# Reordering cross products, gate products and the last V transposes in a chunked delta-rule solve

**Profile.** The page is one execution under the profiler, slowest core; times in us unless marked ns, Lnnn a source line. Parts: engine busy times, 40 slices in busy tenths (PEclk is TensorE's granted clock), DMA queues, the critical chain, the costliest instruction groups (busy, mean ns, idle before and its releaser), DMA issues.

```text
span 866.6 us, 15467 instructions
## 1 busy us (share of the span) xinstructions
PE 773.1 (89%) x5688; PEld 451.1 (52%) x5688; DVE 581.9 (67%) x1404; ACT 470.5 (54%) x1078; POOL 381.0 (44%) x415
## 2 busy tenths in 40 slices
PE   2989258998978999997899997899789999999998
PEld 1455146755636665645675654765234444444443
DVE  4888977858885878795787788567864544444400
ACT  3757625664784765676666389477753333333300
POOL 2376948567794455667364569122330000000000
PEclk9979779998999999898999899999989999999999
DMA  6501120150003023003014000055882422312011
GB/s 202 202 14 36 24 69 30 48 144 6 30 12 107 10 99 97 1 1 119 7 48 128 26 1 26 11 184 136 180 214 73 119 64 73 85 49 73 25 61 36
DMA packets 59937, 62.21 MB, mean 72 GB/s; under 512 B 30392, under 2 KB 45101, under 8 KB 59863
## 3 DMA queue, kind: packets, MB, share of 16 engines
q1 hardware_dynamic: 53526, 44.97, 18.3%
q0 software_dynamic: 4224, 13.11, 5.1%
q10 hardware_dynamic: 2112, 3.15, 1.1%
HBM read 33.69 MB, written 19.73 MB: 62 GB/s over the span
## 4 chain that ended last, share of the span: by engine, by line
PE 61%; DVE 13%; POOL 10%; issue 6%; SPq 5%; DMA 3%; ACT 2%; POOLq 0%; ACTq 0%; DVEq 0%
PE bank L645 14%; PE pd L1962 6%; PE pd L1963 6%; PE pd L1964 6%; SPq L423 5%; PE bank L731 3%; DVE cv L1042 2%; PE bank L805 2%; PE bank L722 2%; PE bank L857 2%; POOL cv L1629 2%; POOL rn L1610 1%; PE bank L833 1%; PE pg L1948 1%; DVE BA L1212 1%
## 5 line engine op out<-in xcount | busy, mean ns | idle before, releaser
L645 PE MATMUL bank<-x_parts,w 128*128 128x512 f16 x576 | 129.1, 382 | 1.5 <-DVE x_parts L999 1.5
L2032 DVE TENSOR_TENSOR hh<-sg,pu 128x512 f32<-128x512 f32 x64 | 44.0, 687 | 93.6 <-ACT sg L2001 91.8
L1914 POOL DMA_DIRECT2D yr<-y_attn x16 | 8.8, 553 | 191.8 <-DMA out<-yr 191.7
L645 PEld LDWEIGHTS bank<-x_parts,w 128*128 128x128 f16 x576 | 56.1, 98 | 68.6 <-issue 5.3
L645 PE MATMUL bank<-w,x_parts 128*128 128x384 f16 x384 | 75.1, 352 | 8.2 <-ACT V L1406 7.6
L2001 ACT ACTIVATE sg<-pg 128x512 f32<-128x512 f32 x64 | 38.0, 594 | 63.7 <-PE pg L1949 63.7
L645 PEld LDWEIGHTS bank<-w,x_parts 128*128 128x128 f16 x384 | 38.5, 105 | 38.4 <-issue 8.0
L1042 DVE SCALAR_TENSOR_TENSOR cv<-raw,taps,cv 128x512 f32<-128x512 f32 x72 | 53.5, 808 | 0.0
L1610 POOL TENSOR_TENSOR rn<-t,mhalf 128x6 f32<-128x6 f32 x16 | 22.8, 1423 | 69.3 <-DVE t L1205 69.3
L1962 PE MATMUL pd<-dw,it 128*128 128x512 f16 x128 | 49.2, 384 | 0.0
L1963 PE MATMUL pd<-dw,it 128*128 128x512 f16 x128 | 49.0, 383 | 0.0
(11 more groups left out here) (309 smaller groups left out, 2056.5 us busy)
## 6 DMA issues: line engine op xcount, KB each, us to landing
xb<-in_x SPq DMA_DIRECT2D x4, 1024.0 KB
xr<-in_x SPq DMA_DIRECT2D x16, 256.0 KB, 2.6
y_attn<-xr SPq DMA_DIRECT2D x16, 256.0 KB
down_rows<-inv SPq DMA_DIRECT2D x8, 512.0 KB, 5.4
yr<-y_attn POOLq DMA_DIRECT2D x16, 256.0 KB, 2.9
out<-yr SPq DMA_DIRECT2D x16, 256.0 KB, 2.0
xn_hi<-x_parts POOLq DMA_DIRECT2D x4, 512.0 KB
xn_lo<-x_parts POOLq DMA_DIRECT2D x4, 512.0 KB
```

The costliest lines, as they stand in the source:

```text
L645: ins = nc.tensor.matmul(out, a, b, start=first and i == 0, stop=last and i == 2)
L2032: v.tensor_tensor(hh[:, i % 2, :], sg[:, i % 2, :], pu[i % 2][:], ALU.mult).then_inc(h_ready, 1)
```

**Timings so far.**

| what | value |
|---|---|
| median of 3 runs | 863.6 us (861.71 to 864.16) |
| the profiled execution's own time | 868.16 us |
| its span | 866.6 us |
| PE busy | 773.1 us (89%), 5688 matmuls |
| DVE (VectorE) busy | 581.9 us (67%) |
| ACT (ScalarE) busy | 470.5 us (54%) |
| POOL (GpSimd) busy | 381.0 us (44%) |
| mean granted TensorE clock | 0.953 of full speed |
| chain of waits, by engine | PE 61%, DVE 13%, POOL 10%, issue 6%, SPq 5%, DMA 3%, ACT 2% |

**Reference program.**

```python
def _step(S, xs):
    qt, kt, vt, gt, bt = xs
    S = S * jnp.exp(gt)[..., None, None]
    pred = jnp.einsum('bhk,bhkv->bhv', kt, S)
    delta = (vt - pred) * bt[..., None]
    S = S + jnp.einsum('bhk,bhv->bhkv', kt, delta)
    return (S, jnp.einsum('bhk,bhkv->bhv', qt, S))
...
o = gated_delta_rule(q, k, v, g, beta)
gate = (hidden_states @ Wg).reshape(b, t, NUM_HEADS, HEAD_V)
o = o * jax.lax.rsqrt(jnp.mean(o * o, -1, keepdims=True) + EPS) * norm_weight
o = o * jax.nn.silu(gate)
return o.reshape(b, t, VALUE_DIM) @ Wo
...
x = x + _L0_attn_ref(xn, ...) + _L0_ffn_ref(xn, ...)
```

**Change tried.** In TensorE's list the products X of chunks 1 and 3 are issued ahead of the two gate products of their rounds; those of chunks 0 and 2 stay where they were. The last V transposes (number 5) move from ahead of round 4's products to behind them. In ScalarE's list the last V copy moves behind the last X2 copy. VectorE now waits for that V copy ahead of the first right sides of a supertile.

```diff
--- before.py
+++ after.py
@@ -739,21 +739,26 @@
                     ins = nc.tensor.transpose(ps[:, 128 * c:128 * c + 128], vTs[n % 5][:, CH * c:CH * c + CH], P.ident[:])
                 ins.then_inc(f, 1)
 
+            def crossed(s, k):
+
+                ps, f = claim(("X", k), s)
+                for h in range(NH):
+                    for even, odd in zip(EVEN, ODD):
+                        ins = nc.tensor.matmul(ps[odd, SUB * h:SUB * h + SUB], BA[even, 0, ch(k, h), odd],
+                                               Tc[even, ch(k, h), :], start=True, stop=True)
+                ins.then_inc(f, 1)
+
             def solve(s):
 
                 pe.wait_ge(t32_step, s.val(T32_STEPS, T32_STEPS - 1))
                 for k in range(NCH + 3):
                     if k in (1, 3):
+                        crossed(s, k)
                         gate_products(s, 2, k // 2)
-                    if 1 <= k < NV - 1:
+                    if 1 <= k < NV - 2:
                         v_transposes(s, k + 1)
-                    if k < NCH:
-                        ps, f = claim(("X", k), s)
-                        for h in range(NH):
-                            for even, odd in zip(EVEN, ODD):
-                                ins = nc.tensor.matmul(ps[odd, SUB * h:SUB * h + SUB], BA[even, 0, ch(k, h), odd],
-                                                       Tc[even, ch(k, h), :], start=True, stop=True)
-                        ins.then_inc(f, 1)
+                    if k in (0, 2):
+                        crossed(s, k)
                     c = k - 1
                     if 0 <= c < NCH:
                         if c == 0:
@@ -795,6 +800,8 @@
                                                    W[BOTTOM, ch(c2, h), BOTTOM], start=True, stop=True)
                             if h == NH - 1:
                                 ins.then_inc(f2, 1)
+                    if k == NV - 2:
+                        v_transposes(s, NV - 1)
 
             def state_products(s, c, name, which):
 
@@ -1172,6 +1179,8 @@
 
             def right_sides(s, c):
 
+                if c == 0:
+                    ready(dve, ("vtr", NV - 1), s)
                 for hf in range(2):
                     u = ("KS", c, hf)
                     filled(dve, u, s)
@@ -1497,12 +1506,14 @@
                 for c in range(NCH):
                     if c in (0, 2):
                         gates(s, 2, c // 2)
-                    v_tokens(s, c + 2)
+                    if c < NCH - 1:
+                        v_tokens(s, c + 2)
                     u = ("X2", c)
                     filled(act, u, s)
                     ps, d = out_of(u)
                     sc.activation(X2s[BOTTOM, c % 2, :, :], ps[BOTTOM, 0:64 * NH].rearrange("p (h c) -> p h c", h=NH),
                                   ACT.Copy).then_inc(d, 1)
+                v_tokens(s, NV - 1)
 
             def q_state(s, c):
                 for hf in range(2):
```

**Predicted.** It took each supertile's solve, a dependent round trip on the chain of waits, as the bound: 0.4 + 1.45, say 1.85 us, times four is 7.4 us, hence 856.2; with 0.8 us allowed, 857.0 us, range 853.8 to 861.5.

**Effect.** Faster: a run takes 0.71% less time than it did.

| what | before | after |
|---|---|---|
| median, 22 runs each | 863.16 us | 857.02 us |
| ratio, 95% interval | | 0.9929 (0.9909 to 0.9949) |
| span of the profiled execution | 866.6 us | 851.5 us |
| PE busy | 773.1 us (89%) | 768.6 us (90%) |
| DVE / ACT / POOL busy | 581.9 / 470.5 / 381.0 us | 578.3 / 470.6 / 381.3 us |

The change takes 0.71% off, 6.1 us (4.4 to 7.9 us by the interval). The two profiled executions lie 15.1 us apart, so they aren't the two medians: 4.5 us of that stands ahead of the first solve, where nothing is changed (VectorE's transpose of the first inverses starts at 109.67 us, before at 114.13). What follows therefore compares stretches of the solves, and takes the total from the timed runs.

A forecast was written before the change was run, and what follows sets the result against it.

The forecast's parts named there:

- The last V transposes: In each solve, ahead of chunk 3's Y and Z: no 1.09 us gate-copy wait, 4.17 us becomes 2.7, saving about 1.45 us.
- Cross product 1: Moved into TensorE's 3.65 us idle gap ahead of gate product (2,0), its 0.47 us saving about 0.4 net per supertile.
- Cross product 3: Stays on TensorE's path in each solve and merely lets VectorE copy earlier; no gain counted.
- Waits behind the solves: After each solve, other waits could swallow gains; 0.8 us allowed for this in the total.
- The way to slower: First right sides held by the last V copy's full 1.14 us every supertile, other gains vanishing: 868.2 us; slower by over 0.3%: 0.05.

**Why the prediction was right.**

It forecast 857.0 us and 857.02 was measured. The main cause is the one that it named: TensorE no longer waits for ScalarE's gate copy ahead of the last V transposes. With the last V transposes and the last V copy moved alone, and the cross products left in place, the back of each solve, from the second woven gate product to the U products, went from 13.90 to 12.70 us in all four supertiles, and the time to 0.9954 (0.9923 to 0.9984) of before; with the early cross products alone the time was 1.0031 (0.9996 to 1.0067). With only TensorE's half of the V move, ScalarE's copies left in their old order, the backs took the same 12.71 us. With only the gate copy moved ahead of an X2 copy in ScalarE's list, and the transposes left in front, the wait was gone too, and the back took 12.74 us in the two solves in which the clock stayed up.

Term by term:

- **The last V transposes, 1.45 us forecast for each solve.** Measured 1.20 alone, and 1.37 where cross product 3 is early as well (13.62 to 12.25 us). The mechanism was right: four copies of ScalarE in a row, 2.80 us in place of 4.17, became the limit. Alone, VectorE is the limit for the difference, since it still copies cross product 3 in that stretch. The copies of 384 columns averaged 486 ns. The Trainium skill (ScalarE: Activation LUTs, section "What ACT_TABLE_LOAD costs") gives 186 ns and 0.833 ns an element for an activation with immediate scale and bias, by estimate 506 ns; this trace agrees within 4%.
- **Cross product 1, 0.4 us forecast in all four solves.** The mechanism held in three of them and failed in the first. It was read from the third, where TensorE waits for a V copy and has a gap. In the first it waits for VectorE's inverses, the V copies are long done, and no gap follows: the product, at the lower clock, starts the gate product 0.64 us later, and its old place behind the gate product gives that back. From the first cross product to the second gate product it took 10.02 us there with the early product and 10.23 without, at a like clock: 0.21 us and not 0.4. In the later solves it is worth 0.54 us: from the first to the second gate product it took 8.15 us with this product between them and 7.61 with it in the gap, in two solves with a like stretch at the lower clock.
- **Cross product 3, forecast at nothing.** It takes 0.50 us ahead of the gate product, where the trace shows it alone, and leaves the back by only 0.28 us when nothing else is moved (13.90 to 13.62), because there it overlapped with the next products. That is a cost of about 0.2 us a solve. With the last V transposes moved it takes 0.45 off the back (12.70 to 12.25), which is the same sum counted in the other order.
- **Waits behind the solves, 0.8 us held back.** None show. From the first U products behind a solve to the first cross product of the next solve it took 116.05, 112.37 and 112.79 us with the change, and 116.49, 113.61 and 113.38 before.
- **The sum.** 4 x 1.37 + 3 x 0.54 + 0.21 - 4 x 0.22 is 6.4 us, an estimate from these rows, inside the measured 4.4 to 7.9. The prediction's 7.4 was 1.0 too high by it, and the 0.8 us that it held back for another reason covered most of that; that the median fell on the forecast to 0.1 us is luck.
- **The way to slower**, the first right sides held by the last V copy, did not come: in the third solve that copy ended at 407.18 us, and the right sides began at 408.05, behind the state products.

What stays open: the sizes of the single moves come from one profile of each kernel, and the totals can't tell the whole change (0.9929, 0.9909 to 0.9949) from one without the early cross product 1 (0.9961, 0.9930 to 0.9992), or from the one with the last V transposes and V copy moved alone (0.9954, 0.9923 to 0.9984).

**What to carry to other kernels.**

Where several engines work off fixed lists, look for a step that doesn't feed the next product but stands ahead of it and waits for a busy engine; put it behind, into the wait that the next product has anyway. Read such a wait in every repetition of the stage before multiplying: here the first of four had another releaser, and the same move brought 0.21 us there where it brought 0.54 in the others. Price a product that is moved by both of its places, and not by its own length: 0.50 us in the new place took only 0.28 off the old one, and a delay of 0.64 us ahead of the gate product was more than paid back behind it. And where the clock varies from solve to solve, compare stretches and runs at a like clock: the early gate copy alone showed no gain in the total, and showed one there.

**What the runs showed of the hardware.**

The granted clock can fall from 2.4 to 1.2 GHz behind a stretch whose waits are all under 1.1 us, and stay up behind the same stretch at another time. With the V transposes and cross products as before and only ScalarE's gate copy moved ahead of an X2 copy, TensorE was busy 1.69 and 1.73 us of 2.40 us in two supertiles, with waits alike to 0.01 us; behind the first the clock averaged 0.63 over 4.4 us and the back took 14.30 us, behind the second it stayed at 1.00 and the back took 12.74. Such a fall cost 1.55 us and, in its solve, ate the gain of that move. With the V transposes in their late place 1 back of 16 had a fall, with them in front 7 of 16; none of the 7 came in the kernel before, and these are eight profiled executions in all, so that late transposes keep the clock up is a guess. The Trainium skill (TensorE: Matmul & The Clock Gate, section "Part 1: The HAM clock gate") says that the clock follows how busy TensorE has recently been and that the moment of a transition varies from run to run. The pair above comes from one execution, so it doesn't test the second; it shows that a stall's length alone doesn't decide a fall.
